# Cross-attention with a mixture of experts: the residual's adds ahead of the sums on GpSimd, the turned rows ahead of the tail's exponential on ScalarE

## What was changed

GpSimd calls `add_bias(t)` before `sums(t + 1, 1 - h)`, no longer after it. ScalarE calls `rows_turned(t - 1)` right behind `tail_values(t)`, before the tail's exponential and the first two groups of exponentials of block t + 1. No operation is added or taken away.

```diff
@@ GpSimd, step
                     if post and placed:
                         scatter(t - 2)
+                    add_bias(t)
                     if more:
                         sums(t + 1, 1 - h)
-                    add_bias(t)
@@ ScalarE, step
                     if more:
                         tail_values(t)
+                    if post:
+                        rows_turned(t - 1)
+                    if more:
                         tail_exp(t + 1)
                         exponentials(t + 1, 1 - h, 0)
                         exponentials(t + 1, 1 - h, 1)
                         high(t + 1, 1 - h, 0)
-                    if post:
-                        rows_turned(t - 1)
                     if more:
                         exponentials(t + 1, 1 - h, 2)
                         high(t + 1, 1 - h, 1)
```

## The program it belongs to

```python
# x: 4096 x 512, ctx: 3202 x 512, one batch
kp = ctx @ Wk.T;  vp = ctx @ Wv.T + bv;  qp = layernorm(x) @ Wq.T + bq
probs = softmax(qp @ kp.T / sqrt(512))
x = x + (probs @ vp) @ Wo.T + bo
# mixture of experts on layernorm(x): 16 experts, top 2, 512 rows at most of each
g = softmax(layernorm(x) @ w_router);  top-2 dispatch
o = (silu(rows @ w_gate) * (rows @ w_fc)) @ w_proj
x = x + sum of the two experts' o, weighted by g
```

## Where the time went without the edit

| | |
|---|---|
| median of 3 runs | 1890.15 us (1887.27 to 1892.12) |
| profiled execution | 1889.9 us |
| its span | 1888.2 us |
| TensorE busy | 1652.8 us (88%) |
| VectorE busy | 1038.8 us (55%) |
| GpSimd busy | 807.5 us (43%) |
| ScalarE busy | 718.9 us (38%) |

### Profiler output for the unedited kernel

The page is one execution under the profiler, slowest core; times in us unless marked ns, Lnnn a source line. Parts: engine busy times, 40 slices in busy tenths (PEclk is TensorE's granted clock), DMA queues, the critical chain, the costliest instruction groups (busy, mean ns, idle before and its releaser), DMA issues. The chain is left out here.

```text
span 1888.2 us, 41578 instructions
## 1 busy us (share of the span) xinstructions
PE 1652.8 (88%) x15821; PEld 1074.0 (57%) x15821; DVE 1038.8 (55%) x2271; ACT 718.9 (38%) x1060; POOL 807.5 (43%) x832
## 2 busy tenths in 40 slices
PE   8999898899988899988899988888899639999973
PEld 4445765667655566656567666566666224555530
DVE  4443465556566555656555656665565445555534
ACT  2333334334334333333433433443333224445530
POOL 1000235544444554444555444455444444566540
PEclk9999999999999999999999999999999859999995
DMA  4210112111111111111211111211111036898969
GB/s 154 76 45 6 47 46 41 36 41 44 43 36 43 39 36 46 41 40 41 40 36 41 41 42 39 45 37 36 47 40 30 21 109 180 218 217 197 218 92 358
DMA packets 202315, 140.93 MB, mean 75 GB/s; under 512 B 135010, under 2 KB 151394, under 8 KB 202148
## 3 DMA queue, kind: packets, MB, share of 16 engines
q1 hardware_dynamic: 179696, 94.27, 18.0%
q0 software_dynamic: 16896, 35.42, 9.7%
q10 hardware_dynamic: 5556, 8.66, 1.2%
HBM read 86.65 MB, written 51.68 MB: 73 GB/s over the span
## 5 line engine op out<-in xcount | busy, mean ns | idle before, releaser
L47 PE MATMUL sc<-qt,kT 128*128 128x128 f16 x3100 | 522.9, 219 | 7.0 <-issue 7.0
L45 PE MATMUL sc<-qt,kT 128*128 128x128 f16 x3100 | 522.9, 219 | 3.6 <-POOL before L810 3.4
L46 PE MATMUL sc<-qt,kT 128*128 128x128 f16 x3100 | 522.8, 219 | 0.0
L45 PE MATMUL acc<-vv,pT 128*128 128x512 f16 x800 | 321.2, 401 | 4.3 <-DVE pT L1046 4.3
L46 PE MATMUL acc<-vv,pT 128*128 128x512 f16 x800 | 320.4, 400 | 0.0
L47 PE MATMUL acc<-vv,pT 128*128 128x512 f16 x800 | 319.8, 400 | 0.0
L45 PEld LDWEIGHTS sc<-qt,kT 128*128 128x128 f16 x3100 | 303.2, 98 | 9.6 <-POOL before L810 3.9
L47 PEld LDWEIGHTS sc<-qt,kT 128*128 128x128 f16 x3100 | 303.3, 98 | 8.5 <-issue 8.5
L46 PEld LDWEIGHTS sc<-qt,kT 128*128 128x128 f16 x3100 | 303.3, 98 | 2.6
L856 POOL TENSOR_TENSOR sum<-sum,s_T 128x512 f32<-128x512 f32 (+1 forms) x160 | 248.6, 1554 | 31.9 <-issue 17.4
L896 ACT ACTIVATE s_T<-sc 128x512 f32<-128x512 f32 (+1 forms) x224 | 119.1, 546 | 359.3 <-PE sc L47 339.3
(11 more groups left out here) (296 smaller groups left out, 2835.2 us busy)
## 6 DMA issues: line engine op xcount, KB each, us to landing
xq<-in_x_dram SPq DMA_DIRECT2D x32, 256.0 KB, 2.6
x_in<-in_x_dram SPq DMA_DIRECT2D x32, 256.0 KB, 2.6
raw_g<-in_L_ffn_w_gate_dram SPq DMA_DIRECT2D x16, 512.0 KB, 7.4
raw_f<-in_L_ffn_w_fc_dram SPq DMA_DIRECT2D x16, 512.0 KB, 10.5
raw_p<-in_L_ffn_w_proj_dram SPq DMA_DIRECT2D x16, 512.0 KB, 3.7
y_dram<-x SPq DMA_DIRECT2D x32, 256.0 KB, 2.5
rows_dram<-row SPq DMA_DIRECT2D x32, 256.0 KB, 2.0
y_sb<-y_dram SPq DMA_DIRECT2D x16, 512.0 KB, 15.4
```

Of the source, the lines that this page charges most:

```text
L45: pe.matmul(out, s_hi, m_hi, start=first, stop=False)
L46: pe.matmul(out, s_hi, m_lo, start=False, stop=False)
L47: return pe.matmul(out, s_lo, m_hi, start=False, stop=last)
```

## On the chip

Faster: a run takes 7.9% less time than it did.

The kernel after the change took 1740.29 us (median of 4 runs, 1737.91 to 1741.38), beside 1888.71 us before (1885.57 to 1892.12): a ratio of 0.9212, 95% interval 0.9192 to 0.9233.

What follows compares the result with a forecast made beforehand. The prediction took TensorE to set the attention loop's pace, with two stops per block. Their 62.8 + 61.1 = 123.9 us, less some 6 us, gave 1890 - 118 = 1772 us, range 1758 to 1798.

Steps and rivals of the forecast that it cites:

- TensorE sets the pace, but it stops twice: Attention loop, 30 blocks: TensorE bounds each, waiting 62.8 us for turned rows and 61.1 us for VectorE's maximum.
- The first stop goes directly: Before the router's matmuls: turned rows evicted ahead of the tail's exponential end some 5 us sooner, removing the 62.8 us wait.
- The second stop goes by a longer way: Before key tile 8's transpose: GpSimd's earlier adds free VectorE's residual, so its maximum comes about on time; 61.1 us.
- The two stops, 123.9 us, are the most that can come back: TensorE's two waits in the attention loop, 62.8 + 61.1 us, taken as the upper limit of the gain.
- Some 6 us for a remnant and for adds beside VectorE's subtractions: Taken off the gain: a remnant of the wait for the maximum, and GpSimd's adds running beside VectorE's subtractions.
- The way to the slow side: Adds slow VectorE's subtractions and transpose; TensorE stops before its scores for 5 us a block: 1920 us; slower 0.02.

## Looking back

### Why the forecast fell short

The forecast was 1772 us; the kernel took 1740.3. The direction was read rightly, and so was what each move does to its own stop. What set the block's time was not, nor was the most that could come back.

**The main cause.** Before the change TensorE did not set the pace of a block: a loop through the other engines did, and once that is gone a second limit holds it at nearly the same length, TensorE with its stop for the turned rows. GpSimd's earlier adds break the loop, ScalarE's earlier eviction of the turned rows takes that stop away, and only both together leave TensorE to its own work. With the earlier eviction alone the kernel took 1891.1 us, no gain (ratio 0.9993, 0.9981 to 1.0005). With the earlier adds alone it took 1878.1 us, 14 us less than the 1892.1 us of before in the same comparison. With both it took 1740.3 us, 148 us less. What is left is TensorE's own work at full clock, with 1.2 us of small stops: 36.05 us a block, where it had been 40.94.

- The first limit was a loop in which TensorE hardly took part: maximum, subtraction, exponentials, GpSimd's sums, its three adds, residual, router, the next block's maxima. Between the residual and the maximum it passes GpSimd and ScalarE once more: ScalarE waits 4.61 us for the query's shift, which GpSimd works out from VectorE's variance, and copies only then the scores that VectorE's maxima wait 2.46 us for. In the trace before, the last step of the maximum starts at 809.57 and again at 849.92, 40.35 us later. With both of TensorE's stops filled with matmuls that nobody reads, its clock stayed at 1.00, which gave TensorE 1.42 us a block back, but the blocks went from 40.94 to 40.47 us only.
- The second limit was TensorE with one stop and the half clock behind it: 40.73 us a block in the kernel with the adds alone, where TensorE stopped 3.65 us for the turned rows and the granted clock had a mean of 0.95. In the kernel before, without the adds beside the subtractions, that stop was 2.3 us at most; how long this limit was there was not measured by itself.

The loop in the trace before (start, duration, instruction, idle time before it):

```profile
809.57 0.29 DVE L1027 TENSOR_TENSOR rm<-rm 128x128 f32<-128x128 f32 x1
...
842.64 0.81 ACT L947 ACTIVATE xqs<-xq,shift_q,rstd_q 128x512 f32<-128x512 f32 x1 [4.61 <-POOL shift_q L848]
...
844.64 0.69 DVE L1020 TENSOR_TENSOR rm<-rm,s_T 128x512 f32<-128x512 f32 x1 [2.46 <-ACT s_T L896]
...
849.92 0.29 DVE L1027 TENSOR_TENSOR rm<-rm 128x128 f32<-128x128 f32 x1
```

**"TensorE sets the pace, but it stops twice": false.** Before the change the stops were mostly TensorE's slack in that loop. That the time of both came back all the same is luck as far as the reasoning goes: the two moves were made together. The block time of 40.36 us that went with it is one period of GpSimd's scatter; the mean of 28 blocks was 40.94. With the eviction alone, 58.5 us of waiting for turned rows in 28 blocks vanished, and the waiting for VectorE grew from 60.2 to 124.6 us.

**"The first stop goes directly" (the turned rows evicted earlier): false when done alone, true once the loop is broken.** The eviction is worth nothing without the adds, and 1878.1 - 1740.3 = 138 us with them.

**"The second stop goes by a longer way" (GpSimd's adds first, then VectorE's residual and maximum): right.** The residual, which had waited 7.66 us for GpSimd's last add, waits no longer, and TensorE's waiting for the maximum fell from 61.1 to 0.2 us.

**"The two stops, 123.9 us, are the most that can come back": the step that put the time outside the range.** It counted empty time only. TensorE also worked slowly: behind a stop of 3.0 us its granted clock read 0.50, that is 1.2 GHz and not 2.4, for about 3 us, and it then came back to 1.00. Summed block by block, one minus the clock times the length, the half clock took 39.7 us of 28 blocks before and none after. In those blocks: 118.7 us of the two stops, and 39.7 of clock, less 26.2 of other stops (33.2 after, 7.0 before), make 132.2 us of the 136.8 measured. Another 12.0 us came outside them: 0.8 ahead of them, about 9 at the last block, some 6 of these from its residual, which had also waited for GpSimd's adds (7.29 us), and some 2 us in the experts' stage, which stay unexplained.

That the clock has its own price was shown by filling the one stop of the kernel with the adds alone: with 4 long matmuls that nobody reads, it took 1859.7 us instead of 1878.1, with a clock of 1.00 in all 28 blocks. The Trainium skill, "TensorE: Matmul & The Clock Gate", section "HAM oscillation — how this bites in real kernels", has it that an idle gap which recurs in every tile is paid each time in matmuls at half clock behind it. The trace agrees in part: 17 of the 28 blocks before lay below 1.00, while 11 stayed at 1.00.

**"Some 6 us for a remnant and for adds beside VectorE's subtractions": too small.** The small stops that remained came to 33.2 us in 28 blocks, 26.2 more than before; the half clock's return outweighed that. The subtraction of 1024 columns went from a mean of 1222 ns to 1718 ns beside GpSimd's adds and sums. The Trainium skill, "SBUF — State Buffer", section "SBUF: two separate sides", says that a GpSimd operation that reads SBUF and a VectorE operation with two SBUF inputs lock one pair of ports in turn; these subtractions have two such inputs, and the trace agrees. The low halves came later too, but none of the 33.2 us is a wait for them.

**The way to the slow side** (the next query's blocks come late) began but stayed small: 6.7 us in ten waits, 0.9 at the longest, not 5 us a block.

### What to carry to other kernels

A stop in the trace is only worth its time if nothing else closes the loop: follow the wait back through the other engines for a whole period, and see whether the chain comes back to where it began with no slack. Where two chains have nearly the same period, moves that gain nothing each can gain much together, so try them together before one is given up. On TensorE, add to a recurring stop what the granted clock loses behind it: here 39.7 us beside 118.7 us of stops.

### What was not expected of the hardware

- Filling TensorE's stop with matmuls that nobody reads made a kernel faster by 18.4 us, through the clock.
- What fills a stop matters, not only how long it is: 30 short f16 matmuls in the stop of the kernel with the adds alone brought waits of up to 2.9 us at the turn of the loop, 34.4 us in 13 times, for which the profile shows no releaser; 4 long f32 ones of about the same length left 16.6 us in 14. The kernel took 1888.1 us with the short ones and 1859.7 with the long ones. The number of matmuls does not decide it by itself: with 29 short ones a block in the two stops of the kernel before, such waits came to 5.2 us in 5 times. What TensorE waits for there was not tried.
